# Gate rows of the expert stage: from a selector product in PSUM to rows fetched from DRAM

## Time and profile before

| | |
|---|---|
| time, median of 3 (lowest to highest) | 901.5 us (898.47 to 901.72) |
| profiled execution: its time, its span | 903.2 us, 901.3 us |
| mean granted TensorE clock | 0.891 |
| TensorE busy | 779.3 us (86%), 5472 matmuls |
| VectorE busy | 586.5 us (65%) |
| ScalarE busy | 436.1 us (48%) |
| GpSimd busy | 326.3 us (36%) |
| chain that ended last | TensorE 49%, VectorE 23%, ScalarE 14%, GpSimd 6% |

### The profile page before, as it was taken

The page is one execution under the profiler, slowest core; times in us unless marked ns, Lnnn a source line. Parts: engine busy times, 40 slices in busy tenths (PEclk is TensorE's granted clock), DMA queues, the critical chain, the costliest instruction groups (busy, mean ns, idle before and its releaser), DMA issues.

```text
span 901.3 us, 15183 instructions
## 1 busy us (share of the span) xinstructions
PE 779.3 (86%) x5472; PEld 585.8 (65%) x5472; DVE 586.5 (65%) x1204; ACT 436.1 (48%) x824; POOL 326.3 (36%) x431
## 2 busy tenths in 40 slices
PE   5887769488989999999999988759773999899996
PEld 3666636365667777767777757548663995566764
DVE  4869432763889964765777756645685436388886
ACT  2453111227445655554555434524337323499995
POOL 5101420243785554543444533345320130044430
PEclk9969669669999999989999989869985558999999
DMA  9600000000122222221222300002000000011111
GB/s 361 192 2 1 1 0 1 1 0 19 52 88 88 88 88 89 87 71 56 69 71 71 110 25 24 24 14 69 1 1 1 5 14 12 0 36 35 37 33 47
DMA packets 15958, 44.72 MB, mean 50 GB/s; under 512 B 2008, under 2 KB 3184, under 8 KB 15288
## 3 DMA queue, kind: packets, MB, share of 16 engines
q1 hardware_dynamic: 15752, 42.83, 15.1%
q0 software_dynamic: 144, 1.05, 0.4%
HBM read 42.82 MB, written 1.05 MB: 49 GB/s over the span
## 4 chain that ended last, share of the span: by engine, by line
PE 49%; DVE 23%; ACT 14%; issue 7%; POOL 6%; DMA 1%; ACTq 1%; DVEq 0%; POOLq 0%
PE ps L532 45%; ACT kpair_r L1052 3%; ACT act_s L1347 3%; DVE x L1453 2%; DVE xn L1375 2%; POOL vpair L416 2%; ACT probs_r L1052 2%; DVE st L1456 2%; DVE hid_h_r L1557 1%; DVE hid_h L1676 1%; POOL probs_r L393 1%; DVE mid_t L1669 1%; DVE early L1730 1%; PE ps L549 1%; ACT kpair L1303 1%
## 5 line engine op out<-in xcount | busy, mean ns | idle before, releaser
L532 PE MATMUL ps<-qT_r,probs_r 128*128 128x512 f32 x768 | 230.6, 403 | 10.1 <-POOL probs_r L393 4.3
L532 PEld LDWEIGHTS ps<-qT_r,probs_r 128*128 128x128 f32 x768 | 143.1, 191 | 45.3 <-POOL probs_r L393 8.3
L532 PE MATMUL ps<-probs_r 128*128 128x512 f32 x288 | 116.3, 444 | 8.4 <-DVE hid_h_r L1557 8.1
L393 POOL TENSOR_TENSOR probs_r<-wring,probs_r 128x512 fp32r<-128x512 f32 x72 | 98.7, 1372 | 51.7 <-ACT probs_r L1052 51.0
L1052 ACT ACTIVATE probs_r<-wring 128x512 fp32r<-128x512 f32 (+1 forms) x128 | 67.7, 530 | 56.3 <-PE ps L532 54.0
L532 PE MATMUL ps<-xn_r,probs_r 128*128 128x512 f32 x288 | 90.9, 397 | 0.0
L371 POOL TENSOR_SCALAR ve<-mv 128x1 f32<-128x1 f32 x64 | 16.0, 250 | 202.1 <-DVE mv L1457 197.6
L1557 DVE TENSOR_TENSOR hid_h_r<-hid_h,probs_r 128x512 fp32r<-128x512 f32 x72 | 53.3, 740 | 39.0 <-ACT probs_r L1052 38.6
L1669 DVE TENSOR_TENSOR mid_t<-act_s,ps 128x512 f32<-128x512 f32 x56 | 38.1, 680 | 59.1 <-ACT act_s L1151 58.9
L400 POOL TENSOR_TENSOR probs_r<-wring,probs_r 128x256 fp32r<-128x256 f32 x56 | 44.1, 787 | 89.6 <-ACT probs_r L1052 89.0
L1151 ACT ACTIVATE act_s<-ps 128x512 f32<-128x512 f32 x72 | 43.0, 597 | 58.3 <-PE ps L532 57.8
(11 more groups left out here) (256 smaller groups left out, 1520.3 us busy)
## 6 DMA issues: line engine op xcount, KB each, us to landing
wring<-w_dram SPq DMA_DIRECT2D x56, 384.0 KB, 3.1
wring<-w_dram SPq DMA_DIRECT2D x32, 256.0 KB, 2.6
late<-late_dram SPq DMA_DIRECT2D x1, 5243.0 KB, 28.3
rows<-rows_dram SPq DMA_DIRECT2D x1, 1316.5 KB, 13.4
ctxT<-ctxT_dram SPq DMA_DIRECT2D x2, 512.0 KB, 8.7
x<-x_dram POOLq DMA_DIRECT2D x1, 1024.0 KB, 7.6
ctx<-ctx_dram SPq DMA_DIRECT2D x1, 1024.0 KB
out_dram<-x SPq DMA_DIRECT2D x8, 128.0 KB, 1.9
```

Of the source, the lines that this page charges most:

```text
L393: pool.tensor_tensor(WL[:, n % 2, 0:W2COLS], wring[:, n % 2, 0:W2COLS], WH[:, n % 2, 0:W2COLS], ALU.subtract).then_inc(Fs[l]["up_lo"], 1)
L532: return pe.matmul(o, lhsT, rhs, start=start, stop=stop, skip_group_check=True)
```

```diff
+        gates_dram = nc.dram_tensor("gates_rows", (EP1, TOK), F32, kind="Internal").ap()
+        gF = kpair[0:EP1, 6144:7168]
+        CW = kpair[:, 4096:6144].rearrange("p (s n) -> p s n", s=4)
...
+        def cw_landed(n):
+
+            return cw_base[n % 4] + 16 * sum(len(cw_rows(m % C1)) for m in range(n % 4, n + 1, 4))
...
+            def gates_in(n):
+                half = n // C1
+                for r, rows_, e in cw_rows(n % C1):
+                    sp.dma_start(CW[r:r + rows_, n % 4, :],
+                                 gates_dram[e:e + 1, half * HALF:(half + 1) * HALF].partition_broadcast(rows_)
+                                 ).then_inc(cw_land[n % 4], 16)
...
                sp.dma_start(wring[:, n % 2, 0:W1COLS], w1_in[n % C1]).then_inc(f3[f"land{n % 2}"], 16)
+                if n == 2:
+                    sp.wait_ge(f3["gT_ready"], 1)
+                    sp.dma_start(gates_dram, gF).then_inc(s_stored, 16)
+                    sp.wait_ge(s_stored, stored_base + 16)
+                    for m in range(4):
+                        gates_in(m)
+                elif n >= 4:
+                    sp.wait_ge(f3["mid"], n - 3)
+                    gates_in(n)
...
-            gates_T(3, EP1)
+            pe.wait_ge(f3["gates"], 1)
+            for t in range(NT):
+                ins = pe.transpose(ps[0:EP1, 1 + t // 4, (t % 4) * P:(t % 4 + 1) * P],
+                                   ld[:, 0:NT * EP1].rearrange("p (t e) -> p t e", t=NT)[:, t, :], ident)
+            ins.then_inc(f3["gT_full"], 1)
...
-                half, c, k = n // C1, n % 2, n % 4
+                half, c = n // C1, n % 2
                 pe.wait_ge(f3["up_lo"], n + 1)
                 if n >= 2:
-                    pe.wait_ge(f3["h"], n - 1)
-                gate_up(ps[:, 4 + (3 * k) % 4, :], c, 0, half)
-                if n >= 1:
-                    pe.wait_ge(f3["act"], n)
-                gate_up(ps[:, 4 + (3 * k + 1) % 4, :], c, 1, half).then_inc(f3["up"], 1)
-                if n >= 1:
-                    pe.wait_ge(f3["mid"], n)
-                mm(ps[:, 4 + (3 * k + 2) % 4, :], sel1[:, (n % C1) * P:(n % C1 + 1) * P],
-                   gT[0:3 * EP1, half * HALF:(half + 1) * HALF]).then_inc(f3["cw"], 1)
+                    pe.wait_ge(f3["act"], n - 1)
+                gate_up(ps[:, 4 + 2 * c, :], c, 0, half)
+                if n >= 2:
+                    pe.wait_ge(f3["mid"], n - 1)
+                gate_up(ps[:, 5 + 2 * c, :], c, 1, half).then_inc(f3["up"], 1)
...
-            gates_evac(3, EP1)
+            act.wait_ge(f["gT_full"], 1)
+            copy(gF[:, :].rearrange("p (a n) -> p a n", a=2), ps[0:EP1, 1:3, :]).then_inc(f["gT_ready"], 1)
...
-                split_unit_begin(3, n, 4 + (3 * n) % 4)
+                split_unit_begin(3, n, 4 + 2 * (n % 2))
...
-            split(ld24, EP1, f3)
+            v.reciprocal(ld24[:, :, E1], rk[:, 0:NT]).then_inc(f3["gates"], 1)
...
-                v.wait_ge(f3["act"], n + 1)
-                v.tensor_tensor(sbuf_t[:, n % 2, :], sbuf_s[:, n % 2, :], ps[:, 4 + (3 * n + 1) % 4, :],
+                v.wait_ge(f3["up"], n + 1)
+                v.wait_ge(cw_land[n % 4], cw_landed(n))
+                v.tensor_tensor(sbuf_t[:, n % 2, :], CW[:, n % 4, :], ps[:, 5 + 2 * (n % 2), :],
                                 ALU.mult).then_inc(f3["mid"], 1)
                 cleaning(n, 0)
                 v.wait_ge(f3["mid"], n + 1)
-                v.wait_ge(f3["cw"], n + 1)
+                v.wait_ge(f3["act"], n + 1)
                 if n >= 2:
                     v.wait_ge(f3["down"], n - 1)
-                v.tensor_tensor(sbuf_h[:, n % 2, :], sbuf_t[:, n % 2, :], ps[:, 4 + (3 * n + 2) % 4, :],
+                v.tensor_tensor(sbuf_h[:, n % 2, :], sbuf_t[:, n % 2, :], sbuf_s[:, n % 2, :],
...
```

More of the change, by code:

```diff
@@ L260, in flamingo_kernel @@
         s_x, s_first, s_early, s_rows, s_late, s_misc, s_out = map(sem, (
-            "x_landed", "first_landed", "early_landed", "rows_landed", "late_landed", "misc_landed", "out_stored"))
+            "x_landed", "first_landed_then_cw0", "early_landed_then_cw1", "rows_landed_then_cw2",
+            "late_landed_then_cw3", "misc_landed_then_gates_stored", "out_stored"))
+        cw_land, cw_base = (s_first, s_early, s_rows, s_late), (32, 32, 16, 16)
+        s_stored, stored_base = s_misc, 96
         s_dve, s_pool = sem("dve_chain"), sem("pool_chain")
@@ L274, in flamingo_kernel, with cw_rows @@
         s_sel3 = sem("sel3_landed")
+        gates_dram = nc.dram_tensor("gates_rows", (EP1, TOK), F32, kind="Internal").ap()
+        gF = kpair[0:EP1, 6144:7168]
+        CW = kpair[:, 4096:6144].rearrange("p (s n) -> p s n", s=4)
+        def cw_rows(c):
+            out_, at = [], c * P
+            while at < (c + 1) * P:
+                e = min(at // I1, E1)
+                end = (c + 1) * P if e == E1 else min((e + 1) * I1, (c + 1) * P)
+                out_.append((at - c * P, end - at, e))
+                at = end
+            return out_
+        def cw_landed(n):
+            return cw_base[n % 4] + 16 * sum(len(cw_rows(m % C1)) for m in range(n % 4, n + 1, 4))
         block = stack.enter_context(nc.Block())
@@ L833, in gate_5 @@
                 pe.wait_ge(f5["up_lo"], n + 1)
[L834 to L837, removed]
+                if n < 2:
+                    pe.wait_ge(f3["act"], FF[3] - 1 + n)
                 else:
@@ L842, in linear_5 @@
             def linear_5(n):
[L843 to L846, removed]
+                if n < 2:
+                    pe.wait_ge(f3["mid"], FF[3] - 1 + n)
                 else:
@@ L901, in _ @@
             pe.wait_ge(w2_ev, 4)
+            pe.wait_ge(f3["gT_ready"], 1)
             up_3(0)
@@ L1652, in _ @@
             link(v.memset(ld24[:, :, E1 + 1:EP1], 0.0))
-            v.tensor_tensor(ld24[:, :, 0:E1], lbv, over(red[:, :], E1), ALU.mult)
+            link(v.tensor_tensor(ld24[:, :, 0:E1], lbv, over(red[:, :], E1), ALU.mult))
             link(v.tensor_scalar(rk[:, 0:NT], rk[:, 0:NT], 1.0, None, ALU.add))
-            link(v.reciprocal(ld24[:, :, E1], rk[:, 0:NT]))
-            split(ld24, EP1, f3)
+            v.reciprocal(ld24[:, :, E1], rk[:, 0:NT]).then_inc(f3["gates"], 1)
             a, f5 = A[4], Fs[5]
```

## The result

The changed kernel takes 904.7 us (median of 19 executions), the kernel before 901.1 us beside it (also 19). The ratio is 1.0041 with a 95% interval of 1.0024 to 1.0057: slower by 0.4%, some 3.7 us, where 892.5 us had been forecast. The profiled execution took 904.71 us with a span of 902.4 us.

A forecast was written before the change was run, and what follows sets the result against it. The prediction took GpSimd to pace about 8 units, then TensorE about 27, then TensorE alternating with unit links for 20; 901.5 - 6.2 - 4.0 + 1.5 was given as 891.8, forecast 892.5 us, range 885 to 903 us.

The forecast's parts named there:

- one matmul in 19: Expert stage, TensorE stretch of about 27 units: one matmul fewer per unit saves 27 x 0.231 = 6.2 us.
- the unbroken chain of 418 matmuls: From 265.53 us TensorE alone is the chain for 96.5 us, 0.231 us a matmul, 4.39 us a unit.
- the condition that VectorE just follows: While keys are cleaned, VectorE's about 4.1 us of work a unit just fits TensorE's new 4.16 us.
- a smaller form: Smaller rival: VectorE's second multiply, reading SBUF only, may slow and eat the gain during key cleaning; no own chance given.
- The first units: GpSimd stretch until 265.5 us, about 8 units: removing a matmul is worth nothing there.
- The last 20 units: Expert units with attention between them: 0.2 us saved each, 4 us in all.
- The start: Before the first unit's first multiply: gates go to DRAM and come back, charged 1.5 us.
- The strongest rival: Gate-row transfers delay weights, each unit ends 0.4 us later, 921 us; chance of slower by over 0.5%: 0.14.

## Why the prediction was wrong

The main cause: the change moved the second operand of the second multiply from PSUM to SBUF, where an instruction that begins while GpSimd's is running waits for it, and VectorE had no room for that while it also cleaned the next attention's keys and values. With that one operand moved in the kernel before, and nothing else (the gates are then not applied), it took 906.9 us, 0.7% more than before; with the SiLU kept in PSUM in the changed kernel, so that the second multiply reads PSUM again, it took 897.4 us, 0.4% less than before. Between the 904.7 us measured and the 892.5 us forecast, that one operand stands for 7.3 of 12.2 us.

- The claim that one matmul in 19 is worth 0.231 us a unit where TensorE sets the pace was right, if a little low. In units 22 to 27, where VectorE has nothing to clean, a unit went from 4.36 to 4.11 us, and without the cleaning units 8 to 27 all run at 4.11 us. The claim was spread over 27 units, while the unbroken chain of 418 matmuls that it was read from holds 22 units of 19.
- The step that failed is the condition that VectorE just follows, with 4.1 us of work against 4.16 us of TensorE. It took VectorE's work from the trace of the kernel before, as if the change left it alone. The second multiply became longer (678 to 916 ns on average in units 8 to 21) and the cleaning steps with it. VectorE was busy for 3.75 us a unit before and 4.41 us after (52.5 of 61.3 us and 61.7 of 65.1 us), more than the 4.11 us that TensorE needs. TensorE waited for it for 5.0 us in these 14 units, where it had not waited before, and each unit took 4.65 us in place of 4.38. In place of the 3.2 us that 14 x 0.231 promised there, they cost 3.8 us. The prediction did name this road, a second multiply that reads SBUF only and may be slower, but as a smaller form that would eat the gain, not turn it round.
- The 4.1 us was itself an average, of a window in which VectorE was busy for 93% of the time. The lengthening did not stay with the one instruction: with one operand moved in the kernel before, VectorE's second multiplies took 2.2 us more in 14 units and its cleaning steps, whose code is unchanged, 6.9 us more (two of them went from 821 to 1147 and from 581 to 982 ns). Why is not shown.
- The first units, taken to be paced by GpSimd, were to lose nothing. They lost 2.3 us (41.1 to 43.5 us for eight). There too VectorE filled up, and with the SiLU in PSUM the eight take 39.9 us. GpSimd's own work was not the pace even before: with the cleaning left out of the kernel before the eight took 36.2 us. A smaller part may be TensorE's clock, which was at half for 6.8 us at the second unit after TensorE had waited for the fetched gates; the changed kernel with its multiplies in the old order kept the full clock there and took 42.8 us for the eight.
- The last 20 units were to gain 0.2 us each, 4 us. From unit 35 to unit 55 they took 112.96 us in place of 114.81, a gain of 1.9 us, and the seven units ahead of them gained 0.3 us where 1.6 had been counted (1.2 us if units are counted from their first matmul). There the units share the engines with an attention, and the cleaning is over. The second multiply is not what holds the rest back, as with the SiLU in PSUM these 20 units took 112.96 us as well; what does wasn't tried. The gain itself is weakly shown. Both traces have TensorE at half its clock for 6.8 us there; in a trace without that, the kernel before, with only the cleaning of earlier units left out, took 111.7 us, so two traces of the same work differ there by more than the gain.
- The start was charged 1.5 us for the way through DRAM and cost 2.5 us: the store took 1.87 us and the first fetch 3.89 us, one after the other on the chain.
- The sum was added up wrongly: 901.5 - 6.2 - 4.0 + 1.5 is 892.8 and not 891.8 us. The forecast of 892.5 us lies beside it either way.
- The strongest rival, transfers that delay the weights, did not come: the weights landed in 3.3 us against 3.1 us, and TensorE stayed full with DMA at 0.54 once the cleaning was gone.

The Trainium skill, "SBUF — State Buffer", section "Who interferes with whom", says that a VectorE instruction with two inputs in SBUF contends with a GpSimd instruction that reads SBUF, and that the one that comes second waits for the first to finish. The trace agrees: of the 14 second multiplies of units 8 to 21 in the changed kernel the six that began while GpSimd's instruction was running took 1.21 to 1.26 us, the seven that began ahead of it 0.68 us, as did the one that met none. With an operand in PSUM, in the kernel before, those of units 2 to 7 took 0.67 to 0.68 us though GpSimd was at work when they began.

## What to carry to other kernels

A matmul taken from a full TensorE is paid only as long as the next engine has room: read that engine's load in the same stretch, and count what the change does to its instructions, the place of their operands included. Before an operand is moved from PSUM to SBUF, look whether GpSimd works in that stretch; if it does, an operand left in PSUM can be worth more than the bank that it holds. Where an engine is busy for 93% of a window, an average of its work is no safe margin: here 0.16 to 0.24 us more on one instruction, on average, came with two to three times as much on its neighbours.

## What the runs showed of the hardware

The wait can be much longer than the instruction, as it takes what is left of GpSimd's. In the changed kernel a second multiply that fell beside one large GpSimd instruction took 2.73 us (start us, us, engine):

```profile
388.51 2.37 POOL L466 TENSOR_TENSOR x<-x,rows 128x1024 f32<-128x1024 f32 x1
388.70 2.73 DVE L1712 TENSOR_TENSOR hid_h<-mid_t,act_s 128x512 f32<-128x512 f32 x1
```

In the kernel before the same pair ran side by side, with the gates in PSUM, and the multiply took 0.69 us:

```profile
384.18 2.38 POOL L428 TENSOR_TENSOR x<-x,rows 128x1024 f32<-128x1024 f32 x1
...
385.43 0.69 DVE L1676 TENSOR_TENSOR hid_h<-mid_t,ps 128x512 f32<-128x512 f32 x1
```

Not every instruction of GpSimd's holds the multiply up. In the changed kernel one that began at 232.64 us inside a memset of GpSimd's, which only writes, took 0.68 us, and ten of the later ones that began beside its small instructions (128x1) took 0.69 us each.

That ScalarE writes its result over its own PSUM bank cost it nothing that the runs show: between 232 and 400 us the SiLU took 581 ns on average, against 593 ns into SBUF. The granted clock fell inside the stage too: in the changed kernel, after TensorE had idled for 3.05 us, 18 matmuls took 0.40 us each at a clock of 0.5, in place of 0.231. Ahead of the stage, code that is the same in all kernels differed by some 3 us between single profiles, with the granted clock in it (0.55 against 0.79 in one stretch): more than most terms of the sum, so that two spans of single profiles don't settle a change of this size.
